# Weaving the first expert slots into the end of the last attention iteration, with shared buffers and no barrier

**Trace summary.** How to read it: one execution, slowest core, us unless ns; L and a number is a source line. 1 busy time by engine, 2 the same in 40 slices (tenths; PEclk the granted TensorE clock), 3 DMA queues, 4 the chain that set the end, 5 groups by cost and what they waited for, 6 DMA issues and landing times. The chain is left out here.

```text
span 1646.1 us, 26195 instructions
## 1 busy us (share of the span) xinstructions
PE 1362.4 (83%) x9465; PEld 636.8 (39%) x9465; DVE 1177.6 (72%) x1894; ACT 975.4 (59%) x2016; POOL 506.9 (31%) x696
## 2 busy tenths in 40 slices
PE   2389989888988798898999899988999999962596
PEld 1144444444444443233333333333333333312585
DVE  3477776776776568877888688885888888603496
ACT  0045765665566465566776677775677777760353
POOL 2224223343443434323004213242122003202487
PEclk9579999999999899899999999998999999995799
DMA  2241222412222231212113121231112303111432
GB/s 80 77 104 60 72 80 53 131 53 80 70 82 87 66 125 59 75 54 72 56 40 92 57 62 40 79 92 46 60 40 78 79 29 109 50 48 47 146 109 63
DMA packets 63908, 119.49 MB, mean 73 GB/s; under 512 B 7491, under 2 KB 42726, under 8 KB 59416
## 3 DMA queue, kind: packets, MB, share of 16 engines
q1 hardware_dynamic: 60456, 109.45, 22.2%
q0 software_dynamic: 3328, 8.41, 1.5%
HBM read 69.98 MB, written 48.98 MB: 72 GB/s over the span
## 5 line engine op out<-in xcount | busy, mean ns | idle before, releaser
L844 DVE TENSOR_REDUCE NM<-slot 128x2 f32<-128x1024 f32 (+2 forms) x896 | 953.1, 1106 | 273.7 <-PE slot L606 169.5
L811 ACT ACTIVATE PT<-stb 128x512 f32<-128x512 f32 x1664 | 863.9, 582 | 434.6 <-PE stb L714 432.0
L714 PE MATMUL stb<-QALL,KALL 64*128 64x512 f32 (+3 forms) x1792 | 584.9, 428 | 10.0 <-ACT PT L811 8.8
L606 PE MATMUL slot<-KALL,QALL 62*128 62x512 f32 (+3 forms) x1792 | 470.3, 462 | 118.3 <-DVE NM L844 86.6
L687 PE MATMUL OB<-PT,VG 128*32 128x512 f32 (+3 forms) x3584 | 447.7, 580 | 14.0 <-POOL PT L1057 13.4
L714 PEld LDWEIGHTS stb<-QALL,KALL 64*128 64x128 f32 x1792 | 281.4, 191 | 299.0 <-ACT PT L811 230.0
L606 PEld LDWEIGHTS slot<-KALL,QALL 62*128 62x128 f32 x1792 | 210.9, 193 | 348.3 <-DVE NM L844 228.3
L1018 POOL TENSOR_SCALAR NMP<-NM 128x16 fp32r<-128x16 f32 x64 | 13.0, 203 | 461.6 <-DVE NM L852 395.0
L1057 POOL TENSOR_SCALAR_AFFINE_SELECT PT<-PT 128x512 f32<-128x512 f32 x128 | 79.5, 635 | 214.2 <-ACT PT L811 214.2
L687 PEld LDWEIGHTS OB<-PT,VG 128*32 128x32 f32 x3584 | 75.3, 110 | 142.2 <-issue 116.0
L613 PE MATMUL slot<-MASKS,IDB 64*128 64x128 bf16 (+1 forms) x1024 | 88.6, 218 | 0.0
(11 more groups left out here) (125 smaller groups left out, 897.6 us busy)
## 6 DMA issues: line engine op xcount, KB each, us to landing
KALL<-k_scratch SPq DMA_DIRECT2D x64, 256.0 KB
QALL<-q_scratch SPq DMA_DIRECT2D x128, 128.0 KB
heads_scratch<-OT SPq DMA_DIRECT2D x32, 512.0 KB, 3.0
q_scratch<-parts SPq DMA_DIRECT2D x32, 256.0 KB
XS<-sorted_scratch SPq DMA_DIRECT2D x40, 192.5 KB, 2.4
k_scratch<-parts SPq DMA_DIRECT2D x14, 512.0 KB
NUM<-heads_scratch SPq DMA_DIRECT2D x8, 512.0 KB, 5.0
REC<-rec_scratch SPq DMA_DIRECT2D x8, 512.0 KB, 4.6
```

Source lines behind the costliest of these rows:

```text
L606: last = nc.tensor.matmul(slot(it)[:, HALF * s:HALF * s + keys], QALL[lo:lo + MROW, g, qt // 4, pp, qt % 4 * P:(qt % 4 + 1) * P], KALL[lo: ...
L714: last = nc.tensor.matmul(o[:, col:col + HALF - off], KALL[lo:lo + KROWS, g, pp, kt * P:(kt + 1) * P], QALL[lo:lo + KROWS, g, half, pp, of ...
L811: nc.scalar.activation(PT[:, n % 2, j, 0:width_of(pieces)], stb[:, m % 3, 0:width_of(pieces)], ACT.Exp, scale=SCALE).then_inc(exp_done[n % ...
L844: emptied(nc.vector.tensor_reduce(NM[:, half, c // HALF, at::8], slot(it)[:].rearrange("p (s k) -> p s k", s=2)[:, :, 0:keys], AX.X, ALU.m ...
```

**Timings so far.**

- median of 3 runs: 1651.06 us (1648.65 to 1653.24)
- profiled execution, its own time: 1647.89 us
- span of the profiled execution: 1646.1 us
- busy share of the span: PE, DVE, ACT, POOL: 83%, 72%, 59%, 31%
- granted TensorE clock, mean of the core: 0.935 of full speed

**Reference program.**

```python
x = L0_attn_x                                     # (4, 1024, 128)
x = x + _layernorm(_L0_attn_ref(_layernorm(x, axis=-1), W_qkv, b_qkv, W_proj, b_proj))   # causal, rotary
x = x + _layernorm(_L0_ffn_ref(_layernorm(x, axis=-1), ...))

def _L0_ffn_ref(x, ...):                          # b, s, h = 4, 1024, 128
    hn = _layernorm(x, ln1_g, ln1_b)
    ...                                           # q, k, v, softmax without a mask, o
    x = x + (o @ wo + bo)
    hn2 = _layernorm(x, ln2_g, ln2_b).reshape(-1, h)
    logits = hn2 @ gate_w + gate_b                # 8 experts
    idx = jnp.argmax(logits, axis=-1)
    mid = jax.nn.relu(jnp.einsum('th,ehf->etf', hn2, w1) + b1[:, None, :])   # 128 -> 512
    y = jnp.einsum('etf,efh->eth', mid, w2) + b2[:, None, :]                 # 512 -> 128
    moe = y[idx, jnp.arange(hn2.shape[0])]
    return x + moe.reshape(b, s, h)
```

**Patch.**

- The plan's end, `tail()`, now holds slot items between the items of the last iteration's tail: 11 slot ticks before `assign`, 6 between it and slot 17, and 28 more, of which 6 only drain. A tick n starts slot n, and does the later stages of the slots before it.
- The first 17 slots take tiles that the first three batches have filled; `choose` works them out on VectorE during the last group's attention, and SyncE loads their rows (13 then, 4 in the tail). The remaining 22 slots are chosen by `assign` after the last batch. In all 39 slots instead of 40.
- The barrier and the second block are gone, and the slot code is unrolled instead of looped. Slot buffers share memory with buffers of attention: XS (a ring of 13 now) with `parts`, `ROT`, `VST`; WS and YS with `VG` and `PT`; XTS and MID with Q; the PSUM tiles with the score tiles and one of the two `slot` tiles.
- A slot's normalization and its sending come 6 ticks behind its start (4 before).
- The last iteration's residual load is issued earlier.

```diff
-PER = 10
-ROUNDS = SLOTS // PER
+PER = 13
+EARLY = 17
+SLOTS_USED = 39
+NORM_LAG = 6
 DEEP = 5
...
+def slot_ticks(a, b, engines="TAVG"):
+    return [("slot", N_IT - 1, n, engines) for n in range(a, b)]
+
+def tail():
+    i = N_IT - 1
+    post = {it[0] if it[0] != "side" else it[2]: it for _, it in after_attention(i) if it[0] != "scatter"}
+    scatters = [it for _, it in after_attention(i) if it[0] == "scatter"]
+    out = [post["heads"], post["den"]] + slot_ticks(0, 3) + [post["rec"], post["out"]] + slot_ticks(3, 6)
+    out += [post["at"]] + slot_ticks(6, 7, "V") + [post["proj"]] + slot_ticks(6, 7, "TAG")
+    out += [post["add"], post["stats"]] + slot_ticks(7, 8) + [post["norm"]] + slot_ticks(8, 9, "T")
+    out += [post["ht"], post["hn"]] + slot_ticks(8, 9, "AVG") + slot_ticks(9, 10) + [("rows", i, PER, EARLY)]
+    out += [post["lg"]] + slot_ticks(10, 11, "T") + [post["count"]] + scatters + slot_ticks(10, 11, "AVG")
+    out += [("assign", i)] + slot_ticks(11, EARLY) + [("rows", i, EARLY, SLOTS_USED)]
+    return out + slot_ticks(EARLY, SLOTS_USED + NORM_LAG)
...
         if i == N_IT - 1:
...
+            side.setdefault(3 * len(steps) + 1, []).append(("choose", i))
+            side.setdefault(3 * len(steps) + 8, []).append(("rows", i, 0, PER))
+            side.setdefault(3 * len(steps) + 9, []).append(("res", i))
...
-    tail = [it for _, it in after_attention(N_IT - 1)]
-    return ticks + [(None, [it]) for it in tail + [("assign", N_IT - 1)]]
+    return ticks + [(None, [it]) for it in tail()]
...
+                def load_rows(a, b):                                            # SyncE
+                    if a == 0:
+                        sp.wait_ge(vg_done, G * N_IT)
+                        sp.wait_ge(rows_known, 1)
+                        sp.wait_ge(s_sorted, 16 * NT * (B - 1))
+                    for n in range(a, b):
+                        if n == EARLY:
+                            sp.wait_ge(rows_known, 2)
+                            sp.wait_ge(s_cleared, 16)
+                            sp.wait_ge(s_filled, 16 * E)
+                            sp.wait_ge(s_sorted, 16 * NT * B)
+                        if n >= PER:
+                            sp.wait_ge(rows_out[n % PER], 16 * (n // PER))
+                        table, s = (0, n) if n < EARLY else (1, n - EARLY)
+                        at = sp.value_load(row_of[table][0:1, s:s + 1], min_val=0, max_val=E * CAP)
+                        sp.dma_start(XS[:, n % PER, :], sorted_d[bass.ds(at, P), :]).then_inc(xs_in[n % PER], 16)
...
+                def do_slot(n):                                                 # VectorE
+                    computed, normed = 0 <= n - 3 < SLOTS_USED, 0 <= n - NORM_LAG < SLOTS_USED
+                    if computed:
+                        add(n - 3)
+                    if 0 <= n - 1 < SLOTS_USED:
+                        bias_rows(n - 1)
+                    if computed:
+                        group(n - 3)
+                    if n < SLOTS_USED:
+                        fetch(n)
+                    if normed:
+                        normalize(n - NORM_LAG)
+                    if computed:
+                        aggregate(n - 3)
+                    if normed:
+                        finish(n - NORM_LAG)
...
+                    elif kind == "slot" and "G" in it[3]:                       # GpSimd
+                        n = it[2]
+                        sent = 0 <= n - NORM_LAG < SLOTS_USED
+                        if 0 <= n - 3 < SLOTS_USED:
+                            inverse(n - 3)
+                        if sent:
+                            send(n - NORM_LAG)
-        end_iteration()
...
-                pipeline(dve, [(add, 3), (bias, 1), (stats, 3), (fetch, 0), (grouped_in, 3), (norm, 4),
-                               (aggregate, 3), (finish, 4)], look_up)
-                pipeline(pool, [(finished_in, 4), (inverse, 3), (send, 4)])
-                pipeline(act, [(turned, 0), (relu, 1)])
-                pipeline(pe, [(turn, 0), (hidden, 1), (back, 2)])
```

More of the change, by code:

```diff
@@ L233, in build_kernel @@
         Y, RES, X1, IDC = (TOK[:, :, a:b] for a, b in ((0, C), (C, 2 * C), (2 * C, 3 * C), (3 * C, ROW)))
[L234 to L236 removed]
+        st6 = sb("st6", [P, NT, 6])
+        mv = sb("mv", [P, NT, 2])
+        rstd = sb("rstd", [P, NT])
         halfneg = sb("halfneg", [P, NT])
@@ L259, in build_kernel @@
         tiles = sb("tiles", [P, E])
+        used = sb("used", [P, E])
         tiles_upto = sb("tiles_upto", [P, E])
         first = sb("first", [P, E])
[L262 to L268, removed]
+        passed = sb("passed", [P, LATE_TABLE, E - 1])
+        owner = sb("owner", [P, LATE_TABLE])
+        tile_of = sb("tile_of", [P, LATE_TABLE])
+        beyond = sb("beyond", [P, LATE_TABLE])
+        row_of = [sb(f"row_of{n}", [P, width], I32) for n, width in enumerate((EARLY_TABLE, LATE_TABLE))]
+        packedf = sb("packedf", [P, LATE_TABLE // DIGITS])
+        packed = [sb(f"packed{n}", [P, width // DIGITS], I32) for n, width in enumerate((EARLY_TABLE, LATE_TABLE))]
+        st6s = sb("st6s", [P, PER, 6])
+        mvs = sb("mvs", [P, PER, 2])
+        rstds = sb("rstds", [P, PER])
         BQ1, BQS, BK1, BKS, BQ2, BK2, G1, B1, G2, B2 = range(10)
@@ L328, in build_kernel @@
         WB = WK[:, E * F:E * (F + C + NF)].rearrange("p (e f) -> p e f", e=E)
-        VG = [sb(f"VG{g}", [P, NT, HG, 32], F32, att) for g in range(G)]
-        PT = sb("PT", [P, 2, HG, HALF], F32, att)
+        XTS = WQ[:, E * F:E * F + 2 * P].rearrange("p (n c) -> p n c", n=2)
+        MID = WQ[:, E * F + 2 * P:E * F + 2 * P + 2 * F].rearrange("p (n f) -> p n f", n=2)
+        WIDE = F + F + C + NF
+        with ExitStack() as shared:
+            VG = [sb(f"VG{g}", [P, NT, HG, 32], F32, shared) for g in range(G)]
+            PT = sb("PT", [P, 2, HG, HALF], F32, shared)
+        WY = sb("WY", [P, G * NT * HG * 32 + 2 * HG * HALF], F32, att)
+        WS = WY[:, 0:DEEP * WIDE].rearrange("p (n w) -> p n w", n=DEEP)
+        YS = WY[:, DEEP * WIDE:DEEP * WIDE + PER * C].rearrange("p (n c) -> p n c", n=PER)
         OT = sb("OT", [P, 2, T], F32, att)
@@ L337, in build_kernel @@
         KRB, KRR = T1[0:NPART].bitcast(BF16)[:, 0:T], T2[0:NPART].bitcast(F32R)
-        parts = sb("parts", [P, NPART, T], F32R, att)
-        ROT = sb("ROT", [P, 2, T], F32, att)
-        VST = sb("VST", [P, NT, C], F32, att)
+        with ExitStack() as shared:
+            parts = sb("parts", [P, NPART, T], F32R, shared)
+            ROT = sb("ROT", [P, 2, T], F32, shared)
+            VST = sb("VST", [P, NT, C], F32, shared)
+        XSM = sb("XSM", [P, (NPART + 3) * T], F32, att)
+        XS = XSM[:, 0:PER * ROW].rearrange("p (n w) -> p n w", n=PER)
         IDF2 = sb("IDF2", [P, 2, P], F32, att)
@@ L411, in build_kernel @@
         slot_use = {it: n for n, it in enumerate(order)}
+        ends = [it for it in order if it[1] == N_IT - 1 and it[0] == "side" and it[2] in ("proj", "ht", "lg", "count")]
+        for n, it in enumerate(ends):
+            slot_use[it] = len(order) - len(ends) + 2 * n
+        last_of_other = order[-len(ends) - 1]
+        other = slots[slot_use[last_of_other] % 2]
+        pY = [other[:, HALF * n:HALF * n + C] for n in range(2)]
         norms = {it[1:]: n for n, it in enumerate(it for it in flat if it[0] == "stats")}
@@ L481, in load_stack, with load_residual @@
                                          qv).then_inc(stack_in[g], 16)
+                def load_residual(i):
+                    if i:
+                        sp.wait_ge(res_out, 16 * min(i, B))
+                    if i >= B:
+                        sp.wait_ge(xn_out, 16 * (i - B + 1))
+                        if i > B:
+                            sp.wait_ge(s_sorted, 16 * NT * (i - B))
+                        sp.dma_start(X1, x1_d[i - B]).then_inc(x1_in, 16)
+                    sp.dma_start(RES, x_t[i] if i < B else xn_d[i - B]).then_inc(res_in, 16)
+                def load_rows(a, b):
[14 more added lines that the diff above has]
+                        sp.dma_start(XS[:, n % PER, :], sorted_d[bass.ds(at, P), :]).then_inc(xs_in[n % PER], 16)
                 for it in flat:
@@ L508, in _ @@
                         sp.dma_start(NUM[:], hv[:, 0:D, :]).then_inc(num_in, 16)
[L509 to L516, removed]
+                        if i < N_IT - 1:
+                            load_residual(i)
+                    elif kind == "res":
+                        load_residual(i)
+                    elif kind == "rows":
+                        load_rows(it[2], it[3])
                     elif kind == "turn":
@@ L583, in _ @@
                                          cut_bufs(("cut", i, "k"))[2][:, n].bitcast(F32)).then_inc(parts_out, 16)
[L584 to L587, removed]
+                for u in range(PER):
+                    sp.wait_ge(rows_out[u], 16 * len(range(u, SLOTS_USED, PER)))
             @block.tensor
```

(149 more changed lines are left out.)

186 lines of the change are left out of this document (40 added, 146 removed).

**Effect.**

| | before | after |
|---|---|---|
| median of 4 runs | 1650.12 us (1648.65 to 1653.24) | 1610.75 us (1608.83 to 1612.36) |
| span of the profiled execution | 1646.1 us | 1606.9 us |

The account below looks back on a forecast made before the run. GpSimd's in-order sends were taken to bound the end: 41 us of slots plus some 5 of barrier and start, cut from 46 to 34 by its backlog, less 5 for a stretched chain, leaves about 29: 1622 us, range 1611 to 1637.

Parts of the forecast that it names:

- 17 slots woven in don't save 17 slots' time: Sends behind the last scatters: only 4 sends and 7 inversions done by about 1530 us, so 34 us gained, not 46.
- allowed 77 us on an average: From about 1530 us GpSimd owes 35 sends at 2.1 to 2.3 us each, 74 to 80 us, the last near 1607.
- the slot work would stretch the tail's own chain by 5 us: Tail after attention: PE and DVE take slot work between the chain's links, part at half clock, costing some 5 us.
- GpSimd sets the pace behind the scatters: Slots behind the scatters: GpSimd, working in order, owes 35 sends at 2.1 to 2.3 us each.
- The longer lag: Slot loop: later normalization should take small waits out, counted in the 2.1 us end of the send pace.
- The strongest way to end slower: Tail: clock stays at half, 17 early slots run serially with the 56 us chain; 1667 us; slower given chance 0.03.

**Why the prediction was right in direction and a quarter short in size.**

Predicted were 1622 us, a gain of 29; measured were 1610.75, a gain of 39.4 us, a quarter of a microsecond below the range.

**The main cause of the gain: slot work left the stretch behind the last batch's scatters, which is worth 19.6 us; the missing barrier most likely brought 10.3 more.** (The scatters are the eight indirect stores with which GpSimd puts the last batch's tokens into their experts' regions.) From their end to the end of the span it took 115.9 us and takes 81.8. With all slots put back behind the assignment, and everything else of the change kept, it took 101.4 us (the kernel 1632.95 us, against 1610.75 with the slots woven in and some 1650 before). So:

- 19.6 us are the weaving's. 10.2 of them are the filling of the slot pipeline: the first send behind the scatters starts 1.4 us after them instead of 11.6 us. The other 9.4 are four sends that lie ahead of the scatters (the 34 distances behind them take 73.3 us, the 38 of the unwoven kernel 82.8).
- 14.5 us are the rest's, by the same two profiles. The first send starts 11.6 us behind the scatters instead of 21.9, 10.3 us; the time from the first send to the last is 6.8 us shorter, 2.2 to 2.3 of them for the slot that is gone; and against that, 2.6 us more lie behind the start of the last send. The 10.3 us are most likely the barrier's: before, VectorE stood idle for 13.2 us ahead of the first slot's weights and fetched them 8.4 us behind the scatters; in the unwoven kernel it stood idle for 1.4 us and fetched them 3.1 us before their end. No run puts the barrier back alone. In the kernel before:

```profile
1538.59 0.43 DVE L1203 COPY WS<-WQ 128x512 f32 x1 [13.23 <-issue]
```

The prediction's step that 17 slots woven in don't save 17 slots' time, because GpSimd's scatters stand ahead of most of their sends, was right: 35 of 39 sends are still owed at 1525 us. From the end of the scatters to the start of the last send it allowed 77 us on an average, and it took 74.7, partly because the last three sends, with no inverse root between them, come 1.3 to 1.4 us apart.

**The step that failed: that the slot work would stretch the tail's own chain by 5 us.** From the copy of the last attention output to the end of the scatters it became 3.5 us shorter (55.8 to 52.3), which is 8.5 of the 10.4 us of gain (39.4 - 29) that the prediction missed. Two things were left out of the sum.

- *The earlier loads of the residual and x1.* The diff moves two loads of 512 KB from between the load of the numerators and the write of the reciprocals to a time within the attention. Before, that write took 2.05 us to issue and the read behind it was issued 6.0 us after it; now 0.33 and 2.35 us. The division starts 13.6 us behind the last copy of attention's output instead of 17.0. With the loads alone put back, it starts 17.5 us behind it, the chain takes 56.9 us, and the stretch up to the end of the kernel is 4.5 us longer. So the slot work itself stretches the chain by 1.0 us where the loads stay in place (56.9 against 55.8), and by nothing where they are moved (52.3 with the slots woven in, 52.5 with all of them behind the assignment), not by 5. The Trainium skill, "DMA: Bandwidth & Descriptors", section "Two DMAs through the same engine are not ordered", says that within one queue of one engine descriptors start in order; the traces fit that, in that the small transfer issued behind the two large ones from SyncE is the one that comes late (6.0 us from its issue to the issue of the read that waits for it, 2.35 without them), though they don't show the order inside an engine.
- *The clock.* The prediction charged the slots to the chain, part of them at a half clock, and credited the chain with nothing. The slot work does delay it: between the transposes and the gate's matmuls TensorE now runs two groups of a slot's matmuls, at the low clock, and the gate starts 6.0 us behind the start of the transposes instead of 3.3, though the transposes themselves end 0.9 us sooner; that is 3.6 us from the end of the transposes. But the slots also keep PE busy, 29.15 us of 38.6 instead of 9.25, and the granted clock of the tail is 0.87 instead of 0.55. The chain's own matmuls get faster by it: the projection takes 2.62 us instead of 3.75, the transposes 1.07 instead of 1.94, the gate 1.85 instead of 3.55, 3.7 us in all. Before, then after:

```profile
1492.70 3.75 PE L664 MATMUL slot<-CONST,AT 128*128 128x128 f32 x16 [18.39 <-DVE AT L871]
1505.82 1.94 PE L649 MATMUL slot<-CONST,TOK 128*128 128x128 f32 x8 [9.37 <-DVE TOK L901]
1509.15 3.55 PE L653 MATMUL slot<-CONST,T 128*128 128x8 f32 x16 [1.39 <-ACT T L775]
```

```profile
1500.19 1.07 PE L720 MATMUL slot<-CONST,TOK 128*128 128x128 f32 x8 [1.31 <-DVE TOK L1169]
1502.71 2.08 PE L756 MATMUL stb<-WQ,WY 128*128 128x128 f32 x8 [1.34 <-ACT WQ L858]
1504.58 1.80 PE L769 MATMUL slot<-WY,WQ 128*128 128x128 f32 x8
1506.22 1.85 PE L724 MATMUL slot<-CONST,T 128*128 128x8 f32 x16
```

  With all slots behind the assignment the granted clock of the same 38.6 us of the tail was 0.54 (1483.49 to 1522.09 us there), and the projection took 3.76 us again. The 3.7 us about pay for the slot work between the links: from the division to the end of the scatters it took 38.9 us before, takes 38.7, and took 38.9 in the unwoven kernel. That the faster matmuls are what cancels the delay is worked out from these rows; no run has the slot work without the higher clock. The Trainium skill, "TensorE: Matmul & The Clock Gate", Part 1, says that the chip sets the share of clock pulses by how busy PE has been recently; the tails agree with that (0.55 and 0.54 with PE busy for about 10 us of 38.6, 0.87 with 29.15).

The rest is small and partly cancels: the attention ended 1.5 us earlier in the profile taken after, which is its scatter from run to run, the sends took some 2.3 us less than allowed, and against that the end of the kernel comes 7.1 us behind the start of the last send, where it was 4.5 us before, which nobody had counted. All kernels without the barrier show 7.0 to 7.1 us; whether the semaphores that the barrier used to clear are behind it wasn't tried.

**The step that was half right: that GpSimd sets the pace behind the scatters.** Its list has no gap there but 0.2 us ahead of each send, at 2.25 us for a slot. But without its power operation, which shortens its part of a slot by a third, the kernel takes 1611.84 us, no less. VectorE's list needs as much: GpSimd then waits for it in every slot, and the sends come 2.17 us apart, and 0.58 more at every fifth. Lightened alone by two additions, VectorE brings 1.4 us behind the scatters, GpSimd alone 2.2, and both together 9.5, down to 2.01 us for a slot. The forecast time of this part came out nearly right because its 2.1 to 2.3 us came from the pace measured before, whatever set it; the reason given for it was half of the reason. A reader of the profile before could have seen as much: PE, VectorE and GpSimd all showed 26 to 27 us of busy time in 30.

**The longer lag.** The prediction expected it to take small waits out of the loop. It does: the sends are 2.25 us apart, against 2.37 with the old lag of 4 put back alone and 2.38 before the change. But it leaves two more sends behind the scatters, and the kernel with a lag of 4 took 1611.75 us, the same.

The strongest way to end slower, that the clock stays at half while all early slots run one after the other, did not come. The matmuls on a slot's first weight matrix (a group of eight) went from 1.91 to 1.06 us within the first slots:

```profile
1476.86 1.91 PE L756 MATMUL stb<-WQ,WY 128*128 128x128 f32 x8
1479.70 1.06 PE L756 MATMUL stb<-WQ,WY 128*128 128x128 f32 x8
```

The higher level did not hold through the tail: the same group took 1.91 us again at 1490.44, 2.08 at 1502.71 and 2.04 at 1516.67 us, and the granted clock of the tail is 0.87, not 1.

**What to carry to other kernels.**

When work is woven into a chain of latencies, ask what it gives the chain as well as what it costs: here the faster matmuls of the chain (3.7 us) about made up for the delay by the slots' matmuls (3.6 us). Of the woven work, what left the end here was only what got through GpSimd's list ahead of the chain's last bulk, its eight scatters (four sends, 9.4 us), plus the pipeline's filling (10.2 us). And in a diff that moves much, price the small moves on the critical chain, such as a large load that no longer stands ahead of a small round trip on the same queue; before lightening an engine, see whether another's list is as long.

**What the runs showed of the hardware that I had not expected.**

- Where GpSimd's multiplication and addition over 128x1024 elements ran (4.43 us for both), VectorE's small operations took as long as one of them. In the changed kernel, timeline:

```profile
1501.35 4.43 POOL L1326 TENSOR_TENSOR TOK<-TOK,BIAS 128x1024 f32<-128x1024 f32 x2 [1.40 <-PE slot L720]
1501.36 2.25 DVE L1063 TENSOR_SCALAR WY<-WY,mvs,rstds 128x128 f32<-128x128 f32 x1
...
1503.65 2.28 DVE L1080 TENSOR_TENSOR WY<-WY,XSM 128x128 f32<-128x128 f32 x1
```

  The same two take 0.33 and 0.29 us elsewhere: some 3.9 us of VectorE's time are lost here, inside the tail. The chain did not wait for them there: VectorE's next link of it, the addition of the gate's bias at 1508.11 us, came after 0.19 us of waiting for TensorE. The Trainium skill, "SBUF — State Buffer", section "SBUF: two separate sides", says that the two engines share a pair of ports under an exclusive lock held for a whole instruction; these rows agree with it.
- Where VectorE looks up five experts from a table, at every fifth slot, the sends come further apart: 2.75 instead of 2.17 us without the power on GpSimd, 2.53 instead of 1.87 with both engines lightened. VectorE shows no instruction for 0.44 us ahead of the weights' copy there (at 1563.30 us of the kernel without the power). That the look-up is the reason is read from the program; no run leaves it out. In the looped kernel before, VectorE was idle for 1.46 us at one turn of the loop, which takes ten slots, and two sends there stood 3.86 us apart (1586.30 and 1590.16).
